# Deformable sampling: A selected for eight groups at once and laid out position by position

### What does this kernel compute?

```python
N, C, H, W = (8, 256, 64, 64)
G, K_ = (8, 3)                       # groups, taps 3 x 3
acc = corner(y0, x0, wy0 * wx0)      # value of a corner times its weight
acc = acc + corner(y0, x1, wy0 * wx1)
acc = acc + corner(y1, x0, wy1 * wx0)
acc = acc + corner(y1, x1, wy1 * wx1)
m = mask.reshape(n, Lo, G, P).transpose(0, 2, 1, 3)
out = jnp.einsum('nglpc,nglp->nglc', acc, m)
out = out.transpose(0, 2, 1, 3).reshape(n, Ho, Wo, c)
out = out.reshape(n, L, c) @ op_w.T + op_b
```

### Which lines change?

Selection products now take all eight groups of a strip at once: 192 columns instead of 96, half as many products and weight loads, two positions to a PSUM bank instead of four. KT and A hold whole strips. A is laid out as position, group, block, so the copies write in the order in which they read, and the sampling products read their 48 positions with G x NBK = 192 elements (768 bytes) between them. The 120 tap positions stand in the order row, column instead of column, row, so that V is loaded by one transfer of 120 KB for each block instead of one of 96 KB for each row of a block row (704 issues instead of 880). The residual tile XR has three buffers instead of four. What is left out below is the bookkeeping that follows from strips in place of half strips.

```diff
-    APOS = 4
+    APOS = 2
...
-    XS = 4
+    XS = 3
...
-        KT = sb("KT", [TR, 2, GH, STRIP * BH, W], BF16)
-        A = sb("A", [Q, 2, GH, NBK, NPOS])
+        KT = sb("KT", [TR, 2, G, STRIP * BH, W], BF16)
+        A = sb("A", [Q, 2, NPOS, G, NBK])
...
-        def rows_through(u):
-
-            s, h = divmod(u, KC)
-            return row_at(s, h, len(strips[s]))
-
-        def share(s, i):
-
-            k = len(strips[s])
-            return range(AB * i // k, AB * (i + 1) // k)
+        def rows_through(s):
+
+            return KC * (strips[s][-1] + 1)
+
+        def share(s, h, i):
+
+            k, at = KC * len(strips[s]), h * len(strips[s]) + i
+            return range(AB * at // k, AB * (at + 1) // k)
...
                 for i, by in enumerate(strips[s]):
-                    for r in range(RH):
-                        corner = v_pad[n, BH * by + r, 0, 0:1]
-                        src = bass.AP(corner.tensor, corner.offset, [[C, RW], [BW * C, NBX], [1, C]])
-                        sp.dma_start(V[r:r + RH * (RW - 1) + 1:RH, s % 2, NBX * i:NBX * (i + 1)], src) \
+                    for bx in range(NBX):
+                        corner = v_pad[n, BH * by, BW * bx, 0:1]
+                        src = bass.AP(corner.tensor, corner.offset, [[WP * C, RH], [C, RW], [1, C]])
+                        sp.dma_start(V[:, s % 2, NBX * i + bx], src) \
                             .then_inc(v_in[s % 2], 16)
...
             nk = blocks_at(s, b) * NBX
             at = b * APOS
-            dst = A[:, u % 2, :, :nk, at:at + APOS]
-            src = psA[:Q, b % 4, :APOS * GH * nk].rearrange("q (a g k) -> q g k a", a=APOS, g=GH)
+            dst = A[:, s % 2, at:at + APOS, :, :nk]
+            src = psA[:Q, b % 4, :APOS * G * nk].rearrange("q (a g k) -> q a g k", a=APOS, g=G)
...
-                nby = blocks_at(u // KC, b)
-                size = GH * nby * NBX
+                nby = blocks_at(s, b)
+                size = G * nby * NBX
                 for a in range(APOS):
                     py, px = divmod(b * APOS + a, BW)
-                    at = (BW - 1) * RH + BH - 1 - (px * RH + py)
+                    at = (BH - 1) * RW + BW - 1 - (py * RW + px)
                     last = nc.tensor.matmul(psA[:, b % 4, a * size:(a + 1) * size], SEL[:, at:at + P],
-                                            KT[:, u % 2, :, py:py + BH * (nby - 1) + 1:BH, px::BW],
+                                            KT[:, s % 2, :, py:py + BH * (nby - 1) + 1:BH, px::BW],
                                             start=True, stop=True)
...
                     for g in range(GH):
                         last = nc.tensor.matmul(psD[CG * g:CG * (g + 1), r % 2, NPOS * bx:NPOS * bx + size],
                                                 V[:, s % 2, k, P * h + CG * g:P * h + CG * (g + 1)],
-                                                A[:, u % 2, g, k, :size], start=True, stop=True)
+                                                A[:, s % 2, :size, GH * h + g, k], start=True, stop=True)
```

More of the change, by code:

```diff
@@ L527, in deform @@
     NS = len(strips)
-    NU = NS * KC
     NBK = STRIP * NBX
@@ L564, in deform @@
         block = ctx.enter_context(nc.Block())
-        V_IMG = [16 * RH * sum(len(strips[s]) for s in range(k, NS, 2)) for k in range(2)]
-        KT_IMG = 16 * PARTS * NU // 2
-        A_IMG = NU * AB
+        V_IMG = [16 * NBX * sum(len(strips[s]) for s in range(k, NS, 2)) for k in range(2)]
+        KT_IMG = 16 * PARTS * NS // 2
+        A_IMG = NS * AB
         def height(by):
@@ L614, in image @@
                     if s + 2 < NS or not last:
-                        sp.wait_ge(d_mm, n * ROWS + rows_through(KC * s + KC - 1))
+                        sp.wait_ge(d_mm, n * ROWS + rows_through(s))
                         sp.sem_inc(passed, 1)
@@ L650, in blocks_at, with copy_matrices @@
             return len(strips[s]) - (strips[s][-1] == NBY - 1 and py >= LAST)
[L652 to L657, removed]
+        def copy_matrices(eng, who, n, s, b):
+            eng.wait_ge(a_mm, n * A_IMG + s * AB + b + 1)
+            if s >= 2:
+                eng.wait_ge(d_mm, n * ROWS + rows_through(s - 2))
             elif not isinstance(n, int) or n > 0:
-                eng.wait_ge(d_mm, (n - 1) * ROWS + rows_through(NU + u - 2))
+                eng.wait_ge(d_mm, (n - 1) * ROWS + rows_through(NS + s - 2))
             nk = blocks_at(s, b) * NBX
             at = b * APOS
-            dst = A[:, u % 2, :, :nk, at:at + APOS]
-            src = psA[:Q, b % 4, :APOS * GH * nk].rearrange("q (a g k) -> q g k a", a=APOS, g=GH)
+            dst = A[:, s % 2, at:at + APOS, :, :nk]
+            src = psA[:Q, b % 4, :APOS * G * nk].rearrange("q (a g k) -> q a g k", a=APOS, g=G)
             if who:
@@ L681, in copy_outputs, with following @@
                 nc.scalar.activation(dst, src, ACT.Copy).then_inc(d_out[0], 1)
-        def following(n, u, last):
-            return [] if last and u + 1 == NU else [(n + (u + 1) // NU, (u + 1) % NU)]
+        def following(n, s, last):
+            return [] if last and s + 1 == NS else [(n + (s + 1) // NS, (s + 1) % NS)]
         def copies(eng, who, n, s, h, i, last):
@@ L689, in copies @@
                 copy_outputs(eng, who, n, s, h, i)
-            for m, v in following(n, KC * s + h, last):
-                for b in share(s, i):
+            for m, v in following(n, s, last):
+                for b in share(s, h, i):
                     if b % 2 == who:
@@ L696, in _, with load_taps @@
         def _(act):
-            parts = taps_t.rearrange("n (r h) (g p) w -> n r h p g w", r=PARTS, g=GH)
-            def load_taps(n, u):
-                s, h = divmod(u, KC)
+            rows = taps_t.rearrange("n a b w -> n (a b) w")
+            parts = rows.rearrange("n (r g p) w -> n r p g w", r=PARTS, g=G)
+            def load_taps(n, s):
                 c0 = NM * strips[s][0]
@@ L703, in load_taps @@
                 for r in range(PARTS):
-                    act.dma_start(KT[TAPP * r:TAPP * (r + 1), u % 2].rearrange("p g y w -> p g (y w)")[:, :, :size],
-                                  parts[n, r, h, :, :, c0:c0 + size]).then_inc(kt_in[u % 2], 16)
+                    act.dma_start(KT[TAPP * r:TAPP * (r + 1), s % 2].rearrange("p g y w -> p g (y w)")[:, :, :size],
+                                  parts[n, r, :, :, c0:c0 + size]).then_inc(kt_in[s % 2], 16)
             load_taps(0, 0)
@@ L716, in image @@
                     for h in range(KC):
-                        u = KC * s + h
                         for i in range(len(strips[s])):
                             copies(act, 0, n, s, h, i, last)
[L720 to L723, removed]
+                    if s + 3 < NS or not last:
+                        act.wait_ge(a_mm, n * A_IMG + AB * (s + 2))
+                        act.sem_inc(passed, 1)
+                        load_taps(n + (s + 3) // NS, (s + 3) % NS)
             images(act, image)
@@ L760, in _, with matrices @@
             pe.wait_ge(sel_done, 1)
-            def matrices(n, u, b):
-                k = u * AB + b
+            def matrices(n, s, b):
+                k = s * AB + b
                 if not isinstance(n, int) or n > 0 or k >= 4:
@@ L766, in matrices @@
                 if b == 0:
-                    pe.wait_ge(kt_in[u % 2], n * KT_IMG + 16 * PARTS * (u // 2 + 1))
-                nby = blocks_at(u // KC, b)
-                size = GH * nby * NBX
+                    pe.wait_ge(kt_in[s % 2], n * KT_IMG + 16 * PARTS * (s // 2 + 1))
+                nby = blocks_at(s, b)
+                size = G * nby * NBX
                 for a in range(APOS):
                     py, px = divmod(b * APOS + a, BW)
-                    at = (BW - 1) * RH + BH - 1 - (px * RH + py)
+                    at = (BH - 1) * RW + BW - 1 - (py * RW + px)
                     last = nc.tensor.matmul(psA[:, b % 4, a * size:(a + 1) * size], SEL[:, at:at + P],
-                                            KT[:, u % 2, :, py:py + BH * (nby - 1) + 1:BH, px::BW],
+                                            KT[:, s % 2, :, py:py + BH * (nby - 1) + 1:BH, px::BW],
                                             start=True, stop=True)
@@ L778, in outputs @@
             def outputs(n, s, h, i):
-                u, r = KC * s + h, row_at(s, h, i)
-                if i == 0:
+                r = row_at(s, h, i)
+                if h == 0 and i == 0:
                     for w in range(2):
-                        pe.wait_ge(a_out[w], n * (A_IMG // 2) + AB // 2 * (u + 1))
-                if h == 0 and i == 0:
-                    pe.wait_ge(v_in[s % 2], n * V_IMG[s % 2] + 16 * RH * sum(len(strips[k]) for k in range(s % 2, s + 1, 2)))
+                        pe.wait_ge(a_out[w], n * (A_IMG // 2) + AB // 2 * (s + 1))
+                    pe.wait_ge(v_in[s % 2], n * V_IMG[s % 2] + 16 * NBX * sum(len(strips[k]) for k in range(s % 2, s + 1, 2)))
```

(4 more changed lines are left out.)

### What did one profiled run look like?

One profiled execution on the slowest core, in us unless ns is written; L12 is line 12 of the kernel. 1 busy time (PEld: TensorE's weight loads), 2 busy tenths in 40 slices (PEclk: granted clock), 3 DMA queues, 4 the chain that ended last, 5 costly groups with the idle time before them and its releaser, 6 DMA issues. The chain is left out here.

```text
span 5140.5 us, 96713 instructions
## 1 busy us (share of the span) xinstructions
PE 4214.8 (82%) x33202; PEld 3422.8 (67%) x33202; DVE 2782.8 (54%) x5709; ACT 2165.2 (42%) x3576; POOL 1309.1 (25%) x1237
## 2 busy tenths in 40 slices
PE   7988888995299888898777769999999999997333
PEld 5666666663266666666666758888888888886222
DVE  1799999998333333333466664555555555543222
ACT  2355555553222212112222246666666656664222
POOL 0255555555311111111255510000000000001565
PEclk7999999997576766766655579999999999998555
DMA  3455555552477777778344443434434434333777
GB/s 107 135 161 161 168 161 171 169 166 75 112 177 186 185 189 189 192 193 191 119 138 141 145 140 132 149 128 136 145 128 143 137 128 147 134 132 115 249 240 241
DMA packets 529746, 803.76 MB, mean 156 GB/s; under 512 B 51803, under 2 KB 381373, under 8 KB 524341
## 3 DMA queue, kind: packets, MB, share of 16 engines
q1 hardware_dynamic: 421764, 497.21, 33.0%
q0 software_dynamic: 54000, 171.49, 10.1%
q10 hardware_dynamic: 53696, 131.29, 8.8%
HBM read 502.35 MB, written 297.47 MB: 156 GB/s over the span
## 5 line engine op out<-in xcount | busy, mean ns | idle before, releaser
L1538 DVE TENSOR_TENSOR h_split<-HM,h_split 128x512 fp32r<-128x512 f32 x568 | 386.9, 692 | 555.1 <-ACT h_split L1502 555.1
L1440 PE MATMUL psY<-w_split,h_split 128*128 128x256 f32 x2272 | 637.8, 281 | 0.0
L1441 PE MATMUL psY<-w_split,h_split 128*128 128x256 f32 x2272 | 631.8, 278 | 0.0
L1442 PE MATMUL psY<-w_split,h_split 128*128 128x256 f32 x2272 | 631.7, 278 | 0.0
L1520 ACT ACTIVATE HM<-psH,b_sb 128x512 f32<-128x512 f32 x568 | 389.2, 685 | 554.9 <-PE psH L1442 546.0
L435 DVE SCALAR_TENSOR_TENSOR psF<-XL,dw_sb,psF 128x512 f32<-128x512 f32 x768 | 547.2, 747 | 15.2 <-PE psF L397 13.9
L1440 PE MATMUL psH<-x_split,w_split 128*128 128x512 f32 x1136 | 453.5, 399 | 59.4 <-ACT HM L1520 51.3
L773 PE MATMUL psA<-KT,SEL 96*128 96x96 bf16 (+2 forms) x3072 | 484.2, 325 | 10.6 <-DMA KT<-taps_t 10.5
L1427 POOL DMA_DIRECT2D ye<-Y x71 | 54.3, 764 | 1649.2 <-DVE Y L1565 1602.2
L665 DVE COPY A<-psA 120x384 f32<-120x384 f32 (+2 forms) x384 | 197.2, 513 | 496.7 <-PE psA L773 496.3
L1442 PE MATMUL psH<-x_split,w_split 128*128 128x512 f32 x1136 | 447.5, 394 | 0.0
(11 more groups left out here) (177 smaller groups left out, 8090.9 us busy)
## 6 DMA issues: line engine op xcount, KB each, us to landing
w_sb<-in_w SPq DMA_DIRECT2D x142, 1024.0 KB, 8.2
V<-v_pad SPq DMA_DIRECT2D x880, 96.0 KB
taps_t<-KB SPq DMA_DIRECT2D x64, 768.0 KB, 3.7
KT<-taps_t ACTq DMA_DIRECT2D x144, 288.0 KB, 7.5
xe<-zero ACTq DMA_DIRECT2D x40, 1024.0 KB
p_XR<-xe SPq DMA_DIRECT2D x71, 512.0 KB, 4.6
ye<-Y POOLq DMA_DIRECT2D x71, 512.0 KB, 4.4
X<-in_x SPq DMA_DIRECT2D x64, 512.0 KB, 5.2
```

Of the source, the lines that this page charges most:

```text
L1440: nc.tensor.matmul(out, a[0], b[0], start=start, stop=False)
L1441: nc.tensor.matmul(out, a[0], b[1], start=False, stop=False)
L1442: return nc.tensor.matmul(out, a[1], b[0], start=False, stop=stop)
L1538: return nc.vector.tensor_tensor(part, whole, high, ALU.subtract)
```

### What were the times without the change?

| what | value |
|---|---|
| time, median of 3 runs | 5145.77 us (5141.76 to 5145.84) |
| profiled execution: time, span | 5142.09 us, 5140.5 us |
| selection products L773, first and last start | 1377.9 and 2468.2 us |
| 1410 to 1544 us (one image): busy of TensorE, its weight loads, VectorE, ScalarE | 124.27, 86.11, 43.81, 27.18 of 134 us |
| granted TensorE clock in that stretch, DMA share | 0.70, 0.73 |
| granted clock, 1705 to 1710 us and 1725 to 1730 us | 0.50, 1.00 |
| V transfers (L606) | 880 issues, 96 KB each |

### Did it help?

Change in run time: -0.38%.

The changed kernel takes 5129.56 us (median of 20 runs, 5114.59 to 5144.28) where the kernel before, beside it, takes 5147.21 us (20 runs): a ratio of 0.9962, 95% interval 0.9952 to 0.9973. That is 18 us faster, where 26 us slower was forecast.

The account below looks back on a forecast made before the run. TensorE, busy 91% of the sampling stage (about 1105 us), was taken as the bound. Sum: 5146 - 26 (selection) - 35 (V) + 88 (strided sampling products) = 5173 us, 8 times in 10 between 5085 and 5390 us.

Parts of the forecast that it names:

- the strided reading of A: Sampling products reading A with 768 bytes between columns: (1.7 - 1.2) x 176 rows = 88 us added, all on TensorE's path.
- What a strided row costs: Row of 64 sampling products: 1.27 us at 1.65 ns a column plus some 0.25 us fixed; taken as 1.7 us.
- the added hindrance: Sampling rows: four reads of distant places were expected to hinder each other, so 1.7 us a row was taken.
- two groups sharing the reading: Sampling products: if two groups at a time share the reading, a row takes 2.8 us, the kernel about 5365 us.
- What eight-group selection saves: Selection products: 1536 fewer, 17 ns fixed each, 26 us saved; a product of 192 columns takes about 334 ns.
- What the transfers of V save: TensorE's waits for V, 64.0 us with 23.6 once at the start: fewer transfers save 35 us.
- That shorter copies give nothing: Sampling stage: copying engines are busy about a third and less, so shorter copies give nothing.

### Why was the prediction wrong?

The forecast was 26 us slower; the kernel came out 18 us faster, at 5129.6 against 5147.2 us. The main cause is that the strided reading of A, which was to cost 88 us, cost almost no time: the sampling products became 54.8 us longer, but TensorE was granted a higher clock in the stage, and the projection, a dense product that the change leaves as it was, became 44.3 us shorter. With the layout of A alone the kernel takes 5146.2 us, no change (1.0003, 0.9989 to 1.0018). What is left are the savings, of which the new transfers of V are the largest: alone they bring 34 us (5112.2 us; 0.9931, 0.9907 to 0.9956).

- **That the strided reading of A lies on TensorE's path with all its cost.** This is the step that failed. It was put at 88 us net, and no change of the projection stood in the sum; both were wrong. About 33 of the 88 us were never charged, as a row came out cheaper (next but one point). The larger part came back: with the layout alone the sampling products rose from 211.7 to 273.5 us, and the projection fell from 315.6 to 257.1 us, because the granted clock was 0.86 instead of 0.70 of 2.4 GHz. Cost 61.8 us, return 58.5 us. That the clock would differ was not asked at all, though the profile before showed it at 0.70, with eight projection products in 2.8 us in some places and in 5.0 in others.
- **That it is the strided reading that raised the clock here**, and not shorter waits or longer selection products, is shown by undoing parts: clock 0.71 with the new transfers alone and with transfers and eight-group selection, 0.86 with the layout alone, and 0.87 with columns 16 bytes apart against 0.71 with 8 bytes, all else equal. With half of V's transfers left out no wait for V is left but the first, and the clock stays at 0.71. Why the reading does this was not settled: doubling the sampling products with adjacent columns gave 0.76, and kernels whose selection products read their taps adjacent had 0.80 to 0.86 with A adjacent too.
- **What a strided row costs** (64 sampling products, a row of blocks for four groups). Four column groups beside each other at 1.65 ns a column gave 1.27 us and 0.25 us fixed, 1.52 us; 0.18 us were added for reads that hinder each other. Measured: 1.55 to 1.57 us at either clock. The mechanism was right, the added hindrance was not there. A bound from two groups sharing the reading, 2.8 us, did not come up.
- **What eight-group selection saves.** 26 us was forecast from 17 ns fixed a product; 9.5 us came. The products of 192 columns take 344 ns and not 334. In the time of the kernel this part cannot be told from nothing: 5119.7 us with it and the new transfers, 5112.2 us with the transfers alone; 5138.9 us with it and the layout, 5146.2 us with the layout alone; the intervals overlap in both pairs. The stage is 9.4 and 8.5 us shorter with it.
- **What the transfers of V save.** 35 us was counted on, and alone they bring 34. That is closer than it can be told: the interval reaches from 23 to 48 us, the stage is 23.7 us shorter, and of the waits for V that went a part came back as other idle time. In the changed kernel they bring less: taking them out costs 9 us (5138.9 us). There, without the first wait, only 2.2 us of waits for V come back, against 45.5 us in the kernel before.
- **That shorter copies give nothing** held, and they were not even shorter: 558 ns on VectorE for 384 columns in either order.

By its median the changed kernel is slower than its best part alone, 5129.6 against 5112.2 us; the two intervals just touch (0.9952 to 0.9973 and 0.9907 to 0.9956).

Left open is the rest of the kernel: from the first product of the routing to the end, the traces span 2629 to 2651 us, a spread of the size of these differences, whatever was changed in the sampling.

### What carries over to other kernels?

When one product's reading is made slower or faster, read the granted clock of the stage beside it and price the dense products in the same stage at either level: with the layout of A alone they returned 58.5 of 61.8 us. Look for operands of TensorE that lie 16 bytes or more apart before counting weight loads: the selection products here, whose bf16 taps lie 16 bytes apart, took 1.65 ns a column at both levels of the clock, and storing the taps in another order one stage earlier, with no instruction added, brought a product of 192 columns from 344 to 129 ns and took 137 us off the kernel (5119.7 to 4982.6 us, with the old layout of A in both). Undo each part of a change that has several, and from both sides: the transfers of V were worth 34 us alone and 9 us beside the other parts.

### What was not expected of the hardware?

- Moving columns of a matmul 8 bytes apart (fp32) were as fast as adjacent ones (213.2 and 213.5 us for all sampling products); 16 bytes apart they took 281.6 us and 768 bytes apart 273.5 us. Four column groups that read in this way at the same time hardly slow each other: a row of 64 records took 1.55 us, where 1.65 ns a column, the price of the selection products, gives 64 x 48 x 1.65 ns / 4 = 1.27 us and leaves 0.28 us.
- Strided reading of A came with a higher granted clock: 0.86 against 0.70 over the stage, and after a wait at the end of an image 1.00 within 5 us, where adjacent reading at the same pace (1.51 us a row) stayed at 0.50 for 19 us up to a stall, and behind it until the projection came. After waits of 3 us or more between 1400 and 2350 us the clock was full again within 13 us in the four kernels with columns 16 bytes or more apart and strided taps, and only after 16 to 42 us in five with adjacent columns or 8 bytes and strided taps (within 23 us where the sampling products were doubled). With the taps adjacent it was high (0.80 to 0.86) without strided reading of A. What the two have in common stays open.
- 120 KB in one transfer to all 120 partitions, in 704 issues, kept the DMA engines busy 0.72 to 0.74 of the time from 1410 to 2349 us, 96 KB to every tenth partition, in 880 issues, 0.77 to 0.79, at about 190 GB/s in both cases (kernels with all of V's transfers, the taps in the old order and no product doubled). Which of the two, the number or the partitions, makes the difference was not separated.
